# Weight rounding rewritten: bf16 steps subtracted on TensorE, part of the scaling on GpSimd

**Profiler page.** How to read it: one execution, slowest core, us unless ns; L and a number is a source line. 1 busy time by engine, 2 the same in 40 slices (tenths; PEclk the granted TensorE clock), 3 DMA queues, 4 the chain that set the end, 5 groups by cost and what they waited for, 6 DMA issues and landing times.

```text
span 179.4 us, 3030 instructions; the slowest of 8 cores (172.4 to 179.4 us)
## 1 busy us (share of the span) xinstructions
PE 117.8 (66%) x812; PEld 78.2 (44%) x812; DVE 142.6 (79%) x264; ACT 83.1 (46%) x134; POOL 92.8 (52%) x60
## 2 busy tenths in 40 slices
PE   4428999004589425959636867669983989634792
PEld 4416883003355304726424445543432943433362
DVE  1365889602999269999995999999699999999953
ACT  0036522500866607455461856959325825655110
POOL 2085223460297716945958696485317029957500
PEclk9957999655857995586955799995799699999579
DMA  3888589797789950316305500000004600000003
GB/s 80 185 263 243 180 127 261 156 182 228 170 170 160 316 231 2 119 33 246 119 0 208 234 2 2 4 0 0 0 0 137 251 0 0 0 0 4 4 0 117
DMA packets 9706, 19.88 MB, mean 111 GB/s; under 512 B 1470, under 2 KB 4952, under 8 KB 9305
## 3 DMA queue, kind: packets, MB, share of 16 engines
q1 hardware_dynamic: 7545, 13.00, 28.1%
q0 software_dynamic: 1584, 5.77, 10.5%
q10 hardware_dynamic: 560, 0.92, 2.2%
HBM read 17.57 MB, written 2.11 MB: 110 GB/s over the span
## 4 chain that ended last, share of the span: by engine, by line
PE 23%; issue 21%; DMA 19%; DVE 17%; POOL 11%; ACT 4%; SPq 3%; DVEq 1%; POOLq 0%; ACTq 0%
POOL w_q L481 7%; DMA gu_rows<-in_w_gu,idx_sb 6%; DMA k_scratch<-pT 5%; DMA q_stack<-q_scratch 5%; PE ps L1192 4%; DMA idx_sb<-in_down_idx 4%; PE ps L1214 3%; PE ps L1025 3%; DVE negmax L814 3%; PE ps L1095 2%; DVE w_amax L698 2%; DVE gu_rows L720 2%; PE ps L1016 2%; SPq L404 2%; POOL h L489 2%
## 5 line engine op out<-in xcount | busy, mean ns | idle before, releaser
L814 DVE TENSOR_REDUCE negmax<-ps 128x2 bf16<-128x512 f32 x32 | 21.5, 681 | 11.4 <-PE ps L1067 11.4
L1067 PE MATMUL ps<-k_stack,q_stack 96*128 96x256 bf16 x64 | 15.3, 333 | 18.5 <-DMA q_stack<-q_scratch 11.8
L613 ACT ACTIVATE pT<-ps 128x512 f32<-128x512 f32 x32 | 18.9, 597 | 13.1 <-PE ps L1081 12.8
L481 POOL TENSOR_TENSOR w_q<-gu_rows,w_step 128x1024 bf16<-128x1024 f32 x7 | 17.7, 2529 | 13.1 <-DVE gu_rows L720 13.1
L1079 PE MATMUL ps<-q_stack,k_stack 96*128 96x256 bf16 x64 | 20.2, 329 | 2.3 <-ACT pT L613 2.3
L1016 PE MATMUL ps<-ident_bf,w_q 128*128 128x128 bf16 x132 | 12.0, 242 | 13.4 <-POOL w_q L481 8.1
L1081 PE MATMUL ps<-ident_bf,negmax 128*128 128x128 bf16 x128 | 20.3, 255 | 0.0
L457 POOL DMA_INDIRECT gu_rows<-in_w_gu,idx_sb x11 | 11.3, 1031 | 13.0 <-DMA idx_sb<-in_down_idx 7.2
L698 DVE TENSOR_REDUCE w_amax<-gu_rows 128x2 f32<-128x1024 f32 x11 | 13.3, 1212 | 5.1 <-DMA gu_rows<-in_w_gu,idx_sb 5.0
L1016 PEld LDWEIGHTS ps<-ident_bf,w_q 128*128 128x128 bf16 x132 | 9.3, 108 | 17.8 <-issue 17.5
L1081 PEld LDWEIGHTS ps<-ident_bf,negmax 128*128 128x128 bf16 x128 | 15.0, 117 | 3.0
(11 more groups left out here) (127 smaller groups left out, 277.9 us busy)
## 6 DMA issues: line engine op xcount, KB each, us to landing
k_stack<-k_scratch SPq DMA_DIRECT2D x12, 128.0 KB, 3.8
q_stack<-q_scratch SPq DMA_DIRECT2D x12, 128.0 KB, 7.0
d_rows<-in_w_down SPq DMA_DIRECT2D x2, 704.0 KB
rope_space<-in_w_down SPq DMA_DIRECT2D x2, 704.0 KB, 4.7
wq_sb<-in_wq SPq DMA_DIRECT2D x1, 1024.0 KB
wout_sb<-in_wout SPq DMA_DIRECT2D x1, 1024.0 KB, 12.9
k_scratch<-pT SPq DMA_DIRECT2D x6, 128.0 KB, 6.1
q_scratch<-pT SPq DMA_DIRECT2D x6, 128.0 KB, 3.5
```

Of the source, the lines that this page charges most:

```text
L481: nc.gpsimd.tensor_tensor(unit_cols(u, w_q), unit_rows(u).rearrange("p w d -> p (w d)"), unit_steps(u), ALU.subtract).then_inc(w_quant, 1)
L613: nc.scalar.activation(pT[:, head % (2 * QUAD)], ps[:, T_BANK + head % 2].rearrange("p (k n) -> p k n", n=N), ACT.Exp, scale=HD ** -0.5).t ...
L814: nc.vector.tensor_reduce(negmax[:, s % QUAD], ps[:, S_BANK + s % 2].rearrange("p (t n) -> p t n", n=N), AX.X, ALU.max, negate=True).then_ ...
L1067: mm = nc.tensor.matmul(ps[:, S_BANK + head % 2, t * N:(t + 1) * N], stack["q"][0:ROWS, head, t * P:(t + 1) * P], stack["k"][0:ROWS, head, ...
```

**Timings so far.**

- time, median of 3 runs: 179.68 us (179.15 to 180.78)
- span of the profiled execution: 179.4 us (cores 172.4 to 179.4)
- VectorE busy: 142.6 us (79%)
- TensorE matmul busy / weight load: 117.8 us (66%) / 78.2 us (44%)
- GpSimd busy: 92.8 us (52%)
- ScalarE busy: 83.1 us (46%)
- shares of the chain that ended last: PE 23%, issue 21%, DMA 19%, DVE 17%, POOL 11%

**Reference program.**

```python
x = x + tanh(g_xattn) * cross_attention(layernorm(x), ctx)      # 32 heads of 16, 256 queries, 256 keys
x = x + tanh(g_ffn) * ffn(layernorm(x))                         # 512 -> 1408 -> 512

def _qlinear(qx, scale_x, scale, W, idx, out_idx=None):
    Wr = W[:, idx]
    w_scale = max(abs(Wr), axis=1) / 448
    qw = fp8_e4m3(Wr / w_scale)                                 # every weight row is rounded
    y = qx * scale_x @ (qw * w_scale).T * scale
    return y if out_idx is None else y[:, out_idx]
# gate and up: (1408 x 512) each; t = silu(g) * u; down: (512 x 1408)
```

**Patch.** ScalarE now writes the absolute values of a unit as bf16 without any factor, so it needs no maximum first. VectorE scales these bf16 steps and applies the floor in one instruction per row set. Seven gu units and the four d units are scaled and added by VectorE as before; for the gu units 3, 5, 7 and 10 GpSimd scales the rows and adds the steps. GpSimd subtracts nothing for weights any more: TensorE transposes the f32 sums (is_transpose, f32) and accumulates the step times minus identity (bf16) on top, in an f32 PSUM bank. So a unit takes pieces of at most 4 blocks, 34 pieces in two alternating banks (before: 11 + 8 pieces). The ring of gathered rows has 6 buffers and the ring of steps 4; the order of units and all slot lists are new, and every weight is transposed by slot 32. The turned attention values share the second half of the bank of the values product, which waits for them, and that product comes last in its slot.

```diff
-GU_RING = 4
-TURN_BLOCKS = 5
-PIECES = {"gu": [(0, 2 * DK)], "d": [(0, TURN_BLOCKS), (TURN_BLOCKS, IK - TURN_BLOCKS)]}
+GU_RING = 6
+STEP_RING = 4
+PIECES = {"gu": [(0, 4), (4, 4)], "d": [(0, 4), (4, 4), (8, 3)]}
-SUM_AT = [-5, 2, 4, 8, 10, 14, 17, 18, 22, 23, 29, 32, 36, 39, 42]
-TURN_AT = [1, 7, 9, 11, 16, 19, 20, 22, 25, 28, 33, 36, 36, 50, 52]
-POOL_FLOORS = [2, 4, 5, 7, 9, 11]
+SUM_AT = [-4, 0, 3, 5, 7, 9, 11, 13, 15, 17, 20, 22, 24, 27, 29]
+TURN_AT = [0, 2, 5, 7, 9, 11, 13, 15, 17, 19, 22, 24, 26, 29, 31]
+BY_POOL = (3, 5, 7, 10)
...
-        w_step = sb("w_step", [P, 2, I])
-        w_q = sb("w_q", [P, 2, I], BF16)
+        w_step = sb("w_step", [P, STEP_RING, I], BF16)
...
-            def quantise(u):
-                nc.gpsimd.tensor_tensor(unit_cols(u, w_q), unit_rows(u).rearrange("p w d -> p (w d)"), unit_steps(u),
-                                        ALU.subtract).then_inc(w_quant, 1)
+            def scale_rows(u):
+                for w in range(rows.shape[1]):
+                    nc.gpsimd.tensor_scalar(rows[:, w, :], rows[:, w, :], unit_numbers(u, w_factor)[:, w:w + 1], 1.0, ALU.mult, ALU.mult).then_inc(w_scaled, 1)
+            def sum_rows(u):
+                for n in range(len(PIECES[UNITS[u]])):
+                    cols = piece_cols(u, n)
+                    nc.gpsimd.tensor_tensor(rows[:, cols], rows[:, cols], step[:, cols], ALU.add).then_inc(w_summed_pool, 1)
...
-                for w in range(rows.shape[1]):
-                    done = nc.scalar.activation(step[:, w * cols:(w + 1) * cols], rows[:, w, :], ACT.Abs, scale=unit_numbers(u, w_shifted)[:, w:w + 1])
-                done.then_inc(w_abs, 1)
+                nc.scalar.activation(unit_steps(u), flat_rows(u), ACT.Abs).then_inc(w_abs, 1)
...
-                nc.vector.tensor_scalar(step, step, STEP_FLOOR, None, ALU.max).then_inc(w_floored, 1)
+                for w in range(shifted.shape[1]):
+                    half = step[:, w * cols:(w + 1) * cols]
+                    nc.vector.tensor_scalar(half, half, shifted[:, w:w + 1], STEP_FLOOR, ALU.mult, ALU.max).then_inc(w_floored, 1)
...
                 for b in range(blocks):
-                    mm = nc.tensor.transpose(ps[:, turn_bank(u, n)].bitcast(BF16)[:, b * P:(b + 1) * P], q[:, (b0 + b) * P:(b0 + b + 1) * P], ident_bf[:])
+                    turned = ps[:, turn_bank(u, n), b * P:(b + 1) * P]
+                    src = slice((b0 + b) * P, (b0 + b + 1) * P)
+                    nc.tensor.matmul(turned, rows[:, src], ident[:], start=True, stop=False, is_transpose=True)
+                    mm = nc.tensor.matmul(turned, step[:, src], minus_bf[:], start=False, stop=True)
...
                     pe.wait_ge(o_copied, k)
+                    pe.wait_ge(o_normed, k)
+                    pe.wait_ge(a_copied, k // 2)
```

More of the change, by code:

```diff
@@ L68 @@
 UNIT_OF = {(kind, n): u for u, (kind, n) in enumerate(zip(UNITS, ORDER))}
-GU_RING = 4
-TURN_BLOCKS = 5
-PIECES = {"gu": [(0, 2 * DK)], "d": [(0, TURN_BLOCKS), (TURN_BLOCKS, IK - TURN_BLOCKS)]}
+GU_RING = 6
+STEP_RING = 4
+BLOCKS = 4
+PIECES = {"gu": [(0, 4), (4, 4)], "d": [(0, 4), (4, 4), (8, 3)]}
 PIECES_BEFORE = [sum(len(PIECES[kind]) for kind in UNITS[:u]) for u in range(len(UNITS) + 1)]
 SCALE_COLS = 2 * IK + DK
[L80 to L83, removed]
-SUM_AT = [-5, 2, 4, 8, 10, 14, 17, 18, 22, 23, 29, 32, 36, 39, 42]
-TURN_AT = [1, 7, 9, 11, 16, 19, 20, 22, 25, 28, 33, 36, 36, 50, 52]
-POOL_FLOORS = [2, 4, 5, 7, 9, 11]
-STEP_BUFFER = [u % 3 for u in range(len(UNITS) - 2)] + [1, 0]
-STEPS_BEFORE = [max((v for v in range(u) if STEP_BUFFER[v] == STEP_BUFFER[u]), default=None) for u in range(len(UNITS))]
-assert all(UNITS[u] == "gu" for u, buffer in enumerate(STEP_BUFFER) if buffer == 2)
+LAST_PIECE = PIECES_BEFORE[-1]
+MAX_AT = [-8, -5, 0, 2, 4, 6, 8, 10, 12, 14, 17, 19, 21, 24, 26]
+ABS_AT = [-7, -4, 1, 3, 5, 7, 9, 11, 13, 15, 18, 20, 22, 25, 27]
+INVERT_AT = [-7, -4, 1, 3, 5, 7, 9, 11, 13, 15, 18, 20, 22, 25, 27]
+FACTOR_AT = [-7, -4, 1, 3, 5, 7, 9, 11, 13, 15, 18, 20, 22, 25, 27]
+FLOOR_AT = [-5, 0, 3, 5, 7, 9, 11, 13, 15, 17, 20, 22, 24, 27, 29]
+SUM_AT = [-4, 0, 3, 5, 7, 9, 11, 13, 15, 17, 20, 22, 24, 27, 29]
+TURN_AT = [0, 2, 5, 7, 9, 11, 13, 15, 17, 19, 22, 24, 26, 29, 31]
+BY_POOL = (3, 5, 7, 10)
+GATHER_BEHIND = 2
 SCALES_AT = 40
 LAG = 2
-WOUT_HEAD = 2
-DOWN_HEADS = (3, 16, 21, 21)
+DOWN_HEADS = (2, 9, 15, 18)
 assert len(DOWN_HEADS) == DK
-VALUES, O_COPY, O_TURN, O_NORM, A_TURN, A_COPY, OUT = 6, 7, 8, 10, 11, 11, 12
+VALUES, O_COPY, O_TURN, O_NORM, A_TURN, A_COPY, OUT = 6, 7, 8, 9, 10, 10, 12
 OUT_SLOT = QUAD * (QUADS - 1) + OUT
-LATE = len(UNITS) - 2
-assert set(UNITS[LATE:]) == {"d"}
-LATE_SLOTS = [range(TURN_AT[u], TURN_AT[u] + len(PIECES[UNITS[u]])) for u in range(LATE, len(UNITS))]
 RESULT_SPLIT = 288
@@ L130, in pieces_at, with floors_before, scaled_before, summed_before @@
 def pieces_at(s):
-    return [(u, n) for u, kind in enumerate(UNITS) for n in range(len(PIECES[kind])) if TURN_AT[u] + n == s]
+    return [(u, n) for u, kind in enumerate(UNITS) for n in range(len(PIECES[kind])) if TURN_AT[u] + n // 2 == s]
+def floors_before(u):
+    return sum(2 if kind == "gu" else 1 for kind in UNITS[:u])
+def scaled_before(u):
+    return sum(2 if kind == "gu" else 1 for v, kind in enumerate(UNITS[:u]) if v in BY_POOL)
+def summed_before(u, by_pool):
+    return sum(len(PIECES[kind]) for v, kind in enumerate(UNITS[:u]) if (v in BY_POOL) == by_pool)
 def quad_at(s, lag):
@@ L240, in flamingo_layer @@
         ps = ctx.enter_context(nc.psum_tensor("ps", [P, 8, 512], F32))
-        S_BANK, T_BANK, O_BANK, W_BANK, J_BANK, Y_BANK = 0, 2, 4, 5, 6, 7
+        S_BANK, T_BANK, O_BANK, Y_BANK = 0, 2, 4, 7
+        W_BANKS = (5, 6)
         OUT_BANKS = (Y_BANK, S_BANK)
[L244 to L248, removed]
+        X_BANKS = V_BANKS = W_BANKS
+        H_BANKS = (6, Y_BANK)
         SCALES_BANK = T_BANK
         WARM_BANK = T_BANK + 1
-        TT_BANKS = (J_BANK, S_BANK)
+        TT_BANKS = (6, S_BANK)
         RESULT_BANKS = (Y_BANK, S_BANK + 1, T_BANK)
@@ L314, in unit_numbers, with flat_rows, piece_cols, wait_summed @@
             return of[:, 2 * IK + ORDER[u]:2 * IK + ORDER[u] + 1]
-        def unit_cols(u, buffer):
-            return buffer[:, u % 2, 0:2 * D if UNITS[u] == "gu" else I]
         def unit_steps(u):
[L322 to L331, removed]
+            return w_step[:, u % STEP_RING, 0:2 * D if UNITS[u] == "gu" else I]
+        def flat_rows(u):
+            return unit_rows(u).rearrange("p w d -> p (w d)")
+        def piece_cols(u, n):
+            b0, blocks = PIECES[UNITS[u]][n]
+            return slice(b0 * P, (b0 + blocks) * P)
+        def wait_summed(eng, u, n):
+            eng.wait_ge(w_summed_pool if u in BY_POOL else w_summed, summed_before(u, u in BY_POOL) + n + 1)
         def wait_rows(eng, u):
@@ L446, in _ @@
             nc.gpsimd.memset(ident_bf[:], 0.0).then_inc(consts, 1)
-            pool.wait_ge(consts, 2)
-            for m in (ident, ident_bf):
-                nc.gpsimd.affine_select(out=m[:], in_=m[:], compare_op=ALU.not_equal, fill=1.0, base=0,
+            nc.gpsimd.memset(minus_bf[:], 0.0).then_inc(consts, 1)
+            pool.wait_ge(consts, 3)
+            for m, value in ((ident, 1.0), (ident_bf, 1.0), (minus_bf, -1.0)):
+                nc.gpsimd.affine_select(out=m[:], in_=m[:], compare_op=ALU.not_equal, fill=value, base=0,
                                         pattern=[[-1, P]], channel_multiplier=1).then_inc(consts, 1)
@@ L474, in _ @@
             nc.gpsimd.memset(ones[:], 1.0).then_inc(ones_set, 1)
-            def quantise(u):
-                pool.wait_ge(w_summed, sum(2 if kind == "gu" else 1 for kind in UNITS[:u + 1]))
-                if u >= 2:
-                    pool.wait_ge(w_turned, PIECES_BEFORE[u - 1])
-                nc.gpsimd.tensor_tensor(unit_cols(u, w_q), unit_rows(u).rearrange("p w d -> p (w d)"), unit_steps(u),
-                                        ALU.subtract).then_inc(w_quant, 1)
-                if UNITS[u] == "gu" and ORDER[u] + GU_RING < IK:
-                    gather(ORDER[u] + GU_RING)
-            def floor_steps(u):
-                pool.wait_ge(w_abs, u + 1)
-                step = unit_steps(u)
-                nc.gpsimd.tensor_scalar(step, step, STEP_FLOOR, None, ALU.max).then_inc(w_floored_pool, 1)
+            def scale_rows(u):
+                pool.wait_ge(w_factored, 2 * u + 2)
+                pool.wait_ge(w_abs, u + 1)
+                rows = unit_rows(u)
+                for w in range(rows.shape[1]):
+                    nc.gpsimd.tensor_scalar(rows[:, w, :], rows[:, w, :], unit_numbers(u, w_factor)[:, w:w + 1], 1.0, ALU.mult, ALU.mult).then_inc(w_scaled, 1)
+            def sum_rows(u):
+                pool.wait_ge(w_floored, floors_before(u + 1))
+                pool.wait_ge(w_scaled, scaled_before(u + 1))
+                rows, step = flat_rows(u), unit_steps(u)
+                for n in range(len(PIECES[UNITS[u]])):
```

(113 more changed lines are left out.)

29 lines of the change are left out of this document (12 added, 17 removed).

**Estimate beforehand.** The prediction took VectorE to bound the attention loop, whose length would stay. From 179.7 us it took 8.5 us saved behind the loop and before the down product and added 4.5 us for TensorE: about 176 us, range 170 to 184.

**Outcome.** Slower: a run takes 2.6% more time than it did.

The kernel became slower: 185.26 us (median of 4, 183.73 to 186.49) against 179.42 us (179.05 to 180.78), a ratio of 1.026 with a 95% interval of 1.018 to 1.034. Medians are of all runs, while ratios leave out runs in a slower state, in which the cores of one die ran longer at a lower granted clock, so the two need not match. The profiled execution has a span of 184.4 us.

What follows compares the result with a forecast made beforehand.

Steps and rivals of the forecast that it cites:

- The charge for TensorE: In the attention loop: TensorE's added transposes and matmuls, after filling idle time, and its new waits cost 4 to 5 us.
- The saving: Behind the loop and before the down product: VectorE's relief and fewer late transposes shorten the path by 8 to 9 us.
- VectorE sets the pace of the old loop: Attention loop: VectorE, busy 17.77 of 18.00 us near its end, bounds it; its load and the loop's length stay.
- VectorE loses about 11 us: Whole kernel: four gu units' sums (6 to 9 us) and part of the floors leave VectorE, about 11 us in all.
- TensorE gets about 20 us more: Nearly all in the loop: 132 blocks each get a 56 ns longer transpose and a second matmul of some 100 ns.
- TensorE's new waits: TensorE, working in order, now also waits for GpSimd's sums and, before each values product, for the copied group.
- Behind the loop 5 us go: Between the loop and the second layer norm: with VectorE's leftover weight work gone, the path loses about 5 us.
- In the feed-forward part 3.7 us go: Feed-forward part: one sum of 2.20 us ahead of the gate scaling and about 1.5 us of late transposes go.
- The strongest rival: Attention loop: TensorE becomes its bound, 0.4 us more a slot over 32 slots, 13 us, giving 184 us; slower's chance 0.33.

**Why the prediction was wrong.**

The prediction said 176 us, in a range of 170 to 184, with 0.54 for faster; measured were 185.3 us and slower. The main cause of the slowdown is the attention loop (first to last row maximum), whose median over the cores grew from 75.0 to 80.4 us and on the slowest core from 75.2 to 85.5 us. Two things made it grow: the second matmul of each block on TensorE, and the waits of the many small pieces for ScalarE's copies out of two alternating PSUM banks. With the subtracting matmuls left out and ScalarE copying before it takes absolute values, the loop was back at 75.1 us and the kernel at 178.6 us. With the copies first alone it took 181.1 us, with the matmuls left out alone 183.3 us.

Two terms of the sum failed. The charge for TensorE was 4 to 5 us, and the loop of the slowest core grew by 10.3. The saving was 8 to 9 us, and 3.9 us of it came (0.2 behind the loop, 3.7 in the feed-forward part); another 1.4 us came unforeseen, from a loop that started earlier. On the median core the charge was nearly right (5.4 us), and there it was the saving that failed.

- VectorE sets the pace of the old loop, and its load in the loop stays as it was. The load is right: 66.7 us busy before and 67.4 after. That it set the pace was read off the loop's last 18 us, at a granted clock of 0.98; over the whole loop VectorE was busy 66.7 of 75.2 us at 0.78. It did not set the pace alone: with each weight transpose of the old kernel issued three times and VectorE's work unchanged, the loop grew by 3.2 us.
- VectorE loses about 11 us. It lost 15.7, 3.5 us of it because each of 14 remaining gate and up sums took 0.25 us less. In the loop its load stayed the same.
- TensorE gets about 20 us more, fills its idle time first, and costs 4 to 5 us. The 20 us are a fair size: a block costs 0.12 us more at full clock and 0.21 us more at half clock, some 15 or 28 us in all. The charge failed, on the slowest core above all. TensorE's busy time in the loop rose from 50 to 54 us to 60 to 68 us over the cores. Idle time of an in-order engine was taken for free room. In the old kernel, with each weight transpose issued three times and nothing else changed, the time rose from 179.5 to 183.6 us.
- TensorE's new waits were sought at GpSimd's sums and at the values product. On the slowest core GpSimd's sums held TensorE for 0.5 us and the product's wait was 0.6 us. What was overlooked is that a down unit has three pieces for two banks: the third waits up to 2.6 us for ScalarE, behind an exponential and 1.37 us of absolute values. The transposes waited 9.3 us for copies on the slowest core, against 4.0 us in the old loop. With the copy put first the kernel took 181.1 us, 4.2 us less.
- The clock was left out. The two matmuls of a block take 0.17 us at full and 0.32 us at half clock. In the old kernel the granted clock in the loop lay between 0.73 and 0.78, and the loops took 73.1 to 75.5 us in no order of it. In the new one a core at 0.95 took 77.2 us and one at 0.84 took 85.5 us, and TensorE's busy time differed by the same 8 us. The loops of eight cores of one program thus spread over 8.3 us instead of 2.4, and the slowest core is the time. That the clock made this spread is read from the traces, no run tested it, and it is not the whole of it: two cores at 0.89 differ by 4.6 us.
- Behind the loop 5 us go. Wrong: 0.2 us did on the slowest core and 0.1 us in the median. In the old kernel with VectorE's late work narrowed the stretch fell by about 3 us, so 5 was too much even alone. In the new kernel the matmuls of the last down unit stand in that stretch, with two waits on copies of 0.85 and 1.14 us on one core. It seems that what VectorE gave, TensorE took; no run moved that unit elsewhere. In the old stretch VectorE was busy 13.24 of 15.00 us, but TensorE 13.72, and a busy share was read as the path.
- In the feed-forward part 3.7 us go (a sum of 2.2 us and 1.5 us of transposes). The size is right: 45.6 us became 41.9 on the slowest core (medians 45.0 and 41.9). The two parts were not tested one by one. Narrowing VectorE's late work in the old kernel took about 1 us off the median.
- The strongest rival had TensorE bound the loop, 0.4 us more a slot, and the time at 184 us. Its number came near partly by luck: it took 13 us of growth and 8.5 us of saving, and measured on the slowest core were 10.3 and 3.9. Its mechanism is half of what happened. TensorE was busy 67.8 of 85.5 us and spent another 9.3 us waiting for copies; leaving out half of the blocks' matmuls gave back only 0.7 us of the median loop, copying first gave 3.3. It was given a third of the chances, with TensorE's load read off the loop's last 18 us, at a granted clock of 0.98, while the whole loop of that trace ran at 0.78.

**What to carry to other kernels.**

Moving work onto an in-order engine that is idle a third of the time is not free where other engines wait for it each round: price it at the lower granted clock too, read its load over the whole loop, and look at the slowest core. When the pieces of a unit outnumber the banks, let the engine that empties the banks do that before its other work of the round; here that was worth 3.3 us of the median loop. And before a saving on a busy engine is booked, look whether another engine is as busy in that stretch: here one of about 5 us came to 0.2.

**What was not expected of the hardware.**

- The granted clock in the loop was about 0.75 with one bf16 transpose per block, 0.83 with three, 0.84 to 0.95 with the new two matmuls per block, and 0.84 to 0.93 with the second of them left out. It was not set by the work alone: with the same two matmuls and ScalarE's copies put first it was 0.92 to 0.97.
- Leaving out 132 matmuls bought little, 0.7 us of median loop.
- The same program on eight cores was granted 0.84 to 0.95 in the same loop, and between those two cores lay 8.3 us of loop. What decides which core gets which clock stays open.
